# Two of each unit's softmax denominator adds on GpSimd, one more on VectorE, none of raw exponentials on TensorE

## The edit

GpSimd adds key tiles 3 and 5 into the accumulators, VectorE tiles 0, 1, 2, 4, 6 and 7. PE multiplies only the accumulators with ones, after the products with the values of tile 7. The order between the two adders is kept by semaphores: GpSimd waits for VectorE's add of the tile before (`dacc_done`), VectorE for GpSimd's (`pool_added`). VectorE waits for the sums on PE ahead of the next unit's first add. The reciprocal moves from before that unit's first adds to between those of tile 1 and tile 2, and the product with it right behind. An exponential waits for whichever engine adds the tile that its buffer held.

```diff
-PE_SUM = 7
-DVE_SUMS = (1, 2, 3, 4, 5, 6)
+DVE_SUMS = (1, 2, 4, 6, 7)
+POOL_SUMS = (3, 5)
 SUMS = 2 * len(DVE_SUMS)
+P_SUMS = 2 * len(POOL_SUMS)
...
-    return u * SUMS + before + (0 if kt == PE_SUM else s + 1)
+    return u * SUMS + before + s + 1
+
+
+def pool_sums_past(n):
+
+    u, kt, s = n // SLOTS, n % SLOTS // 2, n % 2
+    return u * P_SUMS + 2 * sum(k < kt for k in POOL_SUMS) + s + 1
...
+            def add_exponentials(it, u):
+
+                for kt in POOL_SUMS:
+                    for sc in range(2):
+                        n = u * SLOTS + 2 * kt + sc
+                        acc = dacc[:, 2 * sc:2 * sc + 2, :].rearrange("p j n -> p (j n)")
+                        pool.wait_ge(exp_done, it * NS + n + 1)
+                        pool.wait_ge(dacc_done, it * UNITS * SUMS + sums_past(n - 2))
+                        pool.tensor_tensor(acc, acc, probs[:, n % RING, :], ALU.add).then_inc(pool_added, 1)
+
...
                 row_of_maxima(it)
+                add_exponentials(it, 0)
                 for_residual(it)
+                for u in range(1, UNITS):
+                    add_exponentials(it, u)
...
-                def sums(right, start, stop):
+                def sums():
                     for j in range(G):
-                        mm = pe.matmul(ps[D * j:D * j + D, 7, :], ones[:, 0:D], right(j), start=start, stop=stop,
+                        mm = pe.matmul(ps[D * j:D * j + D, 7, :], ones[:, 0:D], dacc[:, j, :], start=True, stop=True,
                                        tile_position=(0, D * j))
-                    return mm
+                    mm.then_inc(den_mm, 1)
...
-                if kt == PE_SUM:
+                for j in range(G):
+                    h = G * (u % HG) + j
+                    mm = pe.matmul(ps[D * j:D * j + D, 6, :], v_sb[:, kt, D * h:D * h + D], exponentials(j),
+                                   start=kt == 0, stop=kt == TT - 1, tile_position=(0, D * j))
+                mm.then_inc(pv_mm, 1)
+                if kt == TT - 1:
...
-                    sums(exponentials, True, False)
                     pe.wait_ge(dacc_done, it * UNITS * SUMS + (u + 1) * SUMS)
-                    sums(lambda j: dacc[:, j, :], False, True).then_inc(den_mm, 1)
-                for j in range(G):
-                    h = G * (u % HG) + j
-                    mm = pe.matmul(ps[D * j:D * j + D, 6, :], v_sb[:, kt, D * h:D * h + D], exponentials(j),
-                                   start=kt == 0, stop=kt == TT - 1, tile_position=(0, D * j))
-                mm.then_inc(pv_mm, 1)
+                    sums()
...
-                    act.wait_ge(dacc_done, it * UNITS * SUMS + sums_past(n - RING))
+                    if (n - RING) % SLOTS // 2 in POOL_SUMS:
+                        act.wait_ge(pool_added, it * UNITS * P_SUMS + pool_sums_past(n - RING))
+                    else:
+                        act.wait_ge(dacc_done, it * UNITS * SUMS + sums_past(n - RING))
...
-                    if n % SLOTS == 0 and u:
+                    if n % SLOTS == 2 and u:
+                        dve.wait_ge(den_mm, it * UNITS + u)
+                    if n % SLOTS == 4 and u:
                         invert(it, u - 1)
-                    if n % SLOTS == 6 and u:
                         outputs(it, u - 1)
...
-                            dve.wait_ge(dacc_done, done - 2)
+                            if kt - 1 in POOL_SUMS:
+                                dve.wait_ge(pool_added, it * UNITS * P_SUMS + pool_sums_past(n - 2))
+                            else:
+                                dve.wait_ge(dacc_done, done - 2)
                             ins = dve.tensor_tensor(acc, acc, probs[:, n % RING, :], ALU.add)
```

More of the change, by code:

```diff
@@ L261, in images @@
         dacc_done = sem("dacc_done")
+        pool_added = sem("pool_added")
         den_mm = sem("den_mm")
@@ L358, in _ @@
             row_of_maxima(B - 1)
+            add_exponentials(B - 1, 0)
             for_residual(B - 1)
+            for u in range(1, UNITS):
+                add_exponentials(B - 1, u)
         @block.sync
```

## What the kernel has to compute

```python
def _L0_conv_ref(x, gn_w, gn_b, qkv_w, qkv_b, proj_w, proj_b):   # x: (8, 256, 32, 32), T = 1024, 8 heads of 32
    ...
    weight = jnp.einsum('bct,bcs->bts', q * scale, k * scale)
    weight = jax.nn.softmax(weight.astype(jnp.float32), axis=-1).astype(weight.dtype)
    h = jnp.einsum('bts,bcs->bct', weight, v)
    ...
    return (xf + h).reshape(b, c, *spatial)

def reference(x, ...):
    x = _L0_conv_ref(x, ...)
    t = _to_tokens(x)
    t = t + _L1_attn_ref(_ln_t(t), ...)     # linear attention over random features
    t = t + _L1_ffn_ref(_ln_t(t), ...)      # routing of tokens to 8 experts
    return _from_tokens(t, x)
```

## Where the time went without the edit

| | |
|---|---|
| median of three runs | 1591.14 us (1587.7 to 1595.94) |
| profiled execution | 1590.59 us, span 1588.8 us |
| busy over the span | PE 1343.9 us (85%), VectorE 1182.2 us (74%), ACT 945.6 us (60%), GpSimd 62.8 us (4%) |
| 753 to 772 us, within the units of one image (19.00 us) | PE 19.00 us, VectorE 17.79 us, ACT 15.89 us, GpSimd 0.00 us; granted TensorE clock 1.00 |

### Profiler output for the unedited kernel

The page is one execution under the profiler, slowest core; times in us unless marked ns, Lnnn a source line. Parts: engine busy times, 40 slices in busy tenths (PEclk is TensorE's granted clock), DMA queues, the critical chain, the costliest instruction groups (busy, mean ns, idle before and its releaser), DMA issues. The chain is left out here.

```text
span 1588.8 us, 23841 instructions
## 1 busy us (share of the span) xinstructions
PE 1343.9 (85%) x9155; PEld 764.5 (48%) x9155; DVE 1182.2 (74%) x1959; ACT 945.6 (60%) x1275; POOL 62.8 (4%) x69
## 2 busy tenths in 40 slices
PE   4999999899989999899989998999999999711233
PEld 3436653476337633764366535663476337301223
DVE  5698669966987689867986798679876985467712
ACT  3684768566855687568847684768566865302112
POOL 2000000000000000000000000000000000000351
PEclk9999999999999999999999999999999999755568
DMA  4501470057003620454024601570047103120249
GB/s 139 140 1 53 105 190 1 28 117 177 27 28 80 152 89 1 108 115 126 1 76 100 172 1 33 115 196 6 28 105 175 41 1 81 53 72 0 63 93 379
DMA packets 64821, 137.85 MB, mean 87 GB/s; under 512 B 13104, under 2 KB 34352, under 8 KB 64704
## 3 DMA queue, kind: packets, MB, share of 16 engines
q1 hardware_dynamic: 56000, 108.19, 27.0%
q0 software_dynamic: 8704, 28.09, 5.5%
HBM read 33.97 MB, written 26.77 MB: 38 GB/s over the span
## 5 line engine op out<-in xcount | busy, mean ns | idle before, releaser
L845 ACT ACTIVATE probs<-ps 128x1024 f32<-128x1024 f32 x512 | 492.7, 1033 | 63.7 <-PE ps L539 59.2
L1239 DVE TENSOR_TENSOR dacc<-dacc,probs 128x1024 f32<-128x1024 f32 x320 | 368.6, 1220 | 0.0
L539 PE MATMUL ps<-q_st,k_st 97*128 97x512 f32 x1024 | 314.2, 427 | 16.8 <-issue 8.5
L539 PEld LDWEIGHTS ps<-q_st,k_st 97*128 97x128 f32 x1024 | 171.0, 188 | 238.1 <-ACT probs L845 169.9
L573 PE MATMUL ps<-probs,v_sb 128*32 128x512 f32 x2048 | 272.2, 603 | 0.0
L1208 DVE RECIPROCAL rec<-ps 128x512 f32<-128x512 f32 x32 | 107.4, 3358 | 54.1 <-PE ps L553 54.1
L573 PEld LDWEIGHTS ps<-probs,v_sb 128*32 128x32 f32 x2048 | 44.0, 108 | 100.7 <-issue 81.6
L831 ACT ACTIVATE v_sb<-ps 128x512 f32<-128x512 f32 x64 | 38.1, 596 | 83.0 <-PE ps L441 82.4
L433 PE MATMUL ps<-xn_hi,w_hi 128*128 128x512 f32 x256 | 82.8, 405 | 5.3 <-ACT xn_hi L857 5.1
L956 ACT ACTIVATE probs<-ps 128x512 f32<-128x512 f32 x128 | 69.0, 594 | 23.5 <-PE ps L738 23.3
L579 PE MATMUL ps<-h_sb,wp_sb 128*128 128x512 f32 x128 | 66.2, 654 | 18.5 <-DVE h_sb L1215 18.5
(11 more groups left out here) (225 smaller groups left out, 2038.1 us busy)
## 6 DMA issues: line engine op xcount, KB each, us to landing
q_st<-hi SPq DMA_DIRECT2D x256, 128.0 KB, 2.4
k_st<-hi SPq DMA_DIRECT2D x128, 128.0 KB, 2.3
q_st<-lo SPq DMA_DIRECT2D x128, 128.0 KB, 2.4
k_st<-lo SPq DMA_DIRECT2D x64, 128.0 KB, 2.3
t_sb<-in_x POOLq DMA_DIRECT2D x8, 1024.0 KB, 5.2
t_rows<-t_tok SPq DMA_DIRECT2D x8, 1024.0 KB, 4.9
ln_rows<-t_sb SPq DMA_DIRECT2D x8, 1024.0 KB, 7.4
out<-t_out SPq DMA_DIRECT2D x16, 512.0 KB, 12.9
```

The lines of the kernel that those rows point to most:

```text
L539: mm = pe.matmul(ps[:, 2 * (n % BANKS) + i, :], k_st[0:STACK + 1, h, kt * P:kt * P + P], q_st[0:STACK + 1, h, half * HALF:half * HALF + HA ...
L845: act.activation(probs[:, n % RING, :], two_banks(2 * (n % BANKS)), ACT.Exp, scale=QK_SCALE).then_inc(exp_done, 1)
L1239: ins = dve.tensor_tensor(acc, acc, probs[:, n % RING, :], ALU.add)
```

## Expected

The add chain between VectorE and GpSimd was to bound the kernel: 15.6 + 1.2 + 4 x 2.6 = 27.2 us a unit, 8.5 us more, 270 us over 32 units, 1861 us. Predicted 1850 us, range 1700 to 1900.

## Measured

The edit cost 16.4% of the run time.

The kernel takes 1852.16 us (median of 4, 1850.43 to 1853.94) against 1591.3 us before: a ratio of 1.164, 95% interval 1.160 to 1.167. It is 261 us slower.

What follows compares the result with a forecast made beforehand.

Steps and rivals of the forecast that it cites:

- The sum itself: Whole kernel: the unit with engines taking turns, 8.5 us longer, adds 270 us over 32 units, giving 1861 us.
- a chain of adds that passes from VectorE to GpSimd and back: Accumulator in each attention unit: passes VectorE, GpSimd, VectorE, GpSimd, VectorE; the last VectorE adds need the last exponentials.
- taking 0.89 us of sums from PE: PE in each unit: its four sums of raw exponentials go, saving 0.89 us, at most 28 us in all.
- They take turns: VectorE and GpSimd adds: each engine waits while the other adds; unit 27.2 us, kernel 1861 us, held the likelier.
- The other way that I named: VectorE's neighbouring adds hide behind GpSimd's: four of ten leave the loop, unit 22.6 us, kernel 1714 us.
- 4 x 2.6: GpSimd's four adds in a unit, 2.6 us each, from a range of 0.87 to 2.6 us scaled from a memset.
- VectorE's wait of 1.21 us for the sums on PE: Before the next unit's first add: VectorE must wait for the sums reading the accumulator, so 1.21 us stays in the loop.
- 27.2 us for a unit: One attention unit if the engines take turns: 15.6 + 1.2 + 4 x 2.6 us, 8.5 us more than before.
- VectorE's own work: VectorE in a unit: ten adds of 1.15 us, reciprocal 3.36 and product 0.69, 15.6 us.
- the 8.5 us by which I had a unit grow: Each of 32 attention units: grows by 8.5 us if the engines take turns, 270 us in all.
- The way to the other side: A GpSimd add takes 0.87 us and hides: PE sets a unit of 17.85 us, kernel 1563 us; faster given 0.05.

## Review

### Why the prediction was right, and where its terms were off

I predicted 1850 us (1700 to 1900), slower; it is 1852 us. The mechanism holds, but two terms of the unit were off and cancelled, and the factor over the units was too even. The sum itself gave 1861 us, and I leaned below it. That the number came within 2 us is luck in part.

**What bounds.** Before, PE set a unit of 18.74 us, busy throughout, and VectorE had 1.21 us to spare. I said that a chain of adds that passes from VectorE to GpSimd and back would take the pace over, and that taking 0.89 us of sums from PE would not count. So it is: PE now idles 6.26 us at the end of a unit, waiting for the accumulator's last add.

**The main cause is the adds on GpSimd.** With GpSimd out and VectorE adding all tiles, all else as in the changed kernel, it took 1696.19 us. Moving two of these tiles to GpSimd thus costs 156 us, though it takes four adds of a unit from VectorE. The 102 us from the kernel before to the one with GpSimd out come with tile 7 on VectorE, the sums that wait for it, and the reciprocal's new place, which no run separates. With GpSimd's two tiles kept, the last tile back on PE and the reciprocal still in its new place, the kernel took 1817.45 us, 223 us more than before.

**They take turns.** I held it likelier that each engine waits while the other adds. The trace shows it: GpSimd's add takes 2.38 us with no VectorE add ahead of it and 3.23 us behind one; VectorE's add takes 3.32 us beside GpSimd's, and ends 1.08 us after it. With VectorE's adds made into passes that read one tile instead of two, and everything else kept, the stretch went from both engines (1.22 us, and 2.38 us in the mean) and the kernel took 1710.03 us in one run. So about 142 of the 261 us are the turns. Without them 14 us are left of the 156 us that the two tiles on GpSimd cost. The other way that I named, neighbouring adds hidden behind GpSimd's, is what that kernel does: three passes ran beside them, and a unit took 23.89 us where I had 22.6 us.

The Trainium skill, "SBUF — State Buffer", section "Who interferes with whom", says that a VectorE instruction with two SBUF inputs contends with a GpSimd instruction that reads SBUF, and one with at most one such input (outside the two-port modes) does not. The two kernels agree on both halves: 3.32 us against 1.22 us.

**GpSimd's price.** From a memset I took 0.87 us for one stream of 1024 elements and up to 2.6 us for an add with three, and put 2.6 us into the sum. An add takes 2.34 us at the least, and 2.38 us in the mean where VectorE's passes read one tile. So the term of 10.4 us for four adds on GpSimd ("4 x 2.6") was too large: with their handovers they take 9.2 us.

The Trainium skill, "GPSIMD Engine Reference", section "Performance versus the Vector engine", gives 4497 ns for 2048 elements; half of it, 2.25 us, is an estimate for 1024, close to the 2.34 us.

**The end of the unit.** I held that VectorE's wait of 1.21 us for the sums on PE stays in the loop as it was. This step failed: it became 3.1 us. The sums wait for an add that comes behind the last exponential, PE idles 6.26 us, the eight matmuls of the sums then take 1.94 us where they took 1.04, which leaves VectorE waiting 2.14 us; and the exponentials of the next unit, whose scores stand behind the sums on PE, keep VectorE waiting 0.96 us more. Before, the reciprocal of 3.36 us stood ahead of the unit's first adds, and they followed it without a wait; I put no price on its move. In sum I had 27.2 us for a unit, and it is 27.65: 1.2 us too much for GpSimd, 1.9 us too little for the end, and 0.2 us too much for VectorE's own work.

**The count.** I multiplied the 8.5 us by which I had a unit grow by 32. In an image two intervals grew by 8.9 us each, the one to the last reciprocal by 4.0 and the stretch to the next image by 10.7: 32.5 us for four units, 8.1 us each. So the larger unit met a smaller factor.

**The way to the other side.** A faster kernel needed an add of 0.87 us on GpSimd that hides. Neither was the case, and even with the turns gone the kernel stayed 116 us slower than before.

### What to carry to other kernels

Handing part of this chain of two-input adds from VectorE to GpSimd relieved neither engine: an add went from 1.14 us on VectorE to 2.34 us on GpSimd, and each engine stood still while the other added. Before such a move, ask whether the two will run at the same time with two SBUF operands each, and whether the sum is one chain; here the wait showed as a longer instruction, not as idle time. And a sum that waits for the last tile's add holds up what stands behind it on PE: here the next scores started only behind the sums.

### What the runs showed that I had not expected

PE's clock fell within units that had had it in full. Granted clock in two stretches of the changed kernel around the idle time, from the windows view (stretch, length, busy time of the engines, granted clock, DMA share, GB/s), and then one before:

```profile
895.00:901.00 6.00, 0.27 (x4) 0.00 (x0) 6.00 (x4) 3.16 (x4) 1.90 (x1) 0.76 0.00 0
901.00:907.00 6.00, 5.47 (x23) 2.23 (x24) 2.90 (x4) 1.96 (x3) 0.00 (x0) 0.68 0.01 3
```

```profile
757.00:763.00 6.00, 6.00 (x41) 2.12 (x41) 4.79 (x3) 3.63 (x5) 0.00 (x0) 1.00 0.01 3
```

After 6.26 us of waiting the mean grant is 0.68, a mix of the full 2.4 GHz and the half of it, and the sums take 1.94 us instead of 1.04. So it was in all 32 units of the changed kernel: 1.77 to 1.94 us, behind waits of 3.19 to 6.27 us. The slower clock thus makes work longer that is in the loop: about 0.9 us of the 2.14 us at the end of a unit.

The wait right ahead of the sums does not decide it alone. With GpSimd out and VectorE adding all tiles, the sums took 1.93 us behind a wait of 3.78 us in one unit, but 1.07 us behind 3.97 us in another, where the scores behind them took 2.08 us. With GpSimd's two tiles kept and tile 7 back on PE, they took 1.07 us behind a wait of 0.92 us in one unit; but there PE had been slow since a wait earlier in that unit (granted clock 0.60 from 874 to 880 us), and the full clock was back by then (1.00 from 883 to 889 us):

```profile
875.31 1.22 PE L564 MATMUL ps<-q_st,k_st 97*128 97x512 f32 x2 [1.59 <-ACT probs L873]
876.46 1.93 PE L598 MATMUL ps<-probs,v_sb 128*32 128x512 f32 x8
...
880.33 1.90 PE L578 MATMUL ps<-probs,cst 128*32 128x512 f32 x8
883.15 1.07 PE L578 MATMUL ps<-dacc,cst 128*32 128x512 f32 x8 [0.92 <-DVE dacc L1271]
```

How long PE must wait for the clock to fall, these runs do not settle.
